# Earlier announcements, fills on another queue and a later rank pick in a graph attention kernel

### What is the reference?

```python
h = jnp.maximum(_layernorm(x, axis=-1), 0.0)
edge_h = jnp.concatenate([h[src], edge_embed], axis=1)
edge_m = jnp.einsum('ef,of->eo', edge_h, a)
powers = -jax.nn.leaky_relu(edge_m @ a_2[0], negative_slope=0.2)
edge_e = jnp.exp(powers)
e_rowsum = segment_sum(edge_e, src, num_segments=6250)
e_rowsum = where(e_rowsum == 0.0, 1e-12, e_rowsum)
h_prime = segment_sum(edge_e[:, None] * edge_m, src, num_segments=6250)
out = x + h_prime / e_rowsum[:, None]
```

### What does the change do?

SyncE announces a group as soon as group g-12 is scattered (`LEAD` is 5), in place of g-8. The five fills 3 to 7 go from SyncE's queue to ScalarE's, one after every second feed. VectorE picks the ranks after four of the eight edge dots, in place of before them. Group 1 is loaded before the place rows are waited for. The final x is loaded before the last loads of groups.

```diff
--- before.py
+++ after.py
@@ -65,6 +65,7 @@
 
 FETCH = 5
 AHEAD = 3
+LEAD = RG - 2
 PLACE_BUFS = 4
 BLOCKS = -(-TILES // P)
 
@@ -113,7 +114,10 @@
 
     hi = g0 + n - 1
     assert not any(g0 < g <= hi for g in FIRST_GROUP)
-    if n > 2:
+    if g0 < RG:
+        for g in range(g0, hi):
+            feed_group(g, chunk_of(g0))
+    elif n > 2:
         with engine.Fori(g0, hi) as g:
             feed_group(g, chunk_of(g0))
     elif n == 2:
@@ -352,6 +356,9 @@
             return feed_g[:, bass.ds(slot, 1), :].rearrange("p g (u r) -> p (g u) r", r=ROW)
 
         FILL_AHEAD = 8
+        fill_chunk = [c for c in range(len(CHUNKS)) for _ in range(CHUNKS[c] + 1)]
+
+        HEAD_FILLS, EARLY_FILLS = 2, range(CHUNKS[0] + 1, STEP_ROUND[2])
         for c in range(1, len(CHUNKS)):
             for r in range(FIRST[c], FIRST[c] + CHUNKS[c]):
                 assert r >= ROUNDS - 2 or r + FILL_AHEAD >= STEP_ROUND[c] + CHUNKS[c] + 1
@@ -385,13 +392,11 @@
                 sp.dma_start(ordered_g[bass.ds(r * RG, RG), :, :].rearrange("g p r -> p g r"),
                              empty[:, :, :].to_broadcast([P, RG, GT * ROW])).then_inc(filled[c], 16)
 
-            fill_chunk = [c for c in range(len(CHUNKS)) for _ in range(CHUNKS[c] + 1)]
-
             load(0, 0, 0)
+            load(1, 1, 1)
             sp.wait_ge(place_stored, 32)
             for k in range(AHEAD):
                 load_places(k, k)
-            load(1, 1, 1)
 
             def pass_on(r, k, first, last=False):
 
@@ -406,24 +411,28 @@
                     sp.wait_ge(place_hot_done, g + AHEAD - PLACE_BUFS + 1)
                 load_places(g + AHEAD, (k + AHEAD) % RG)
 
-            fills = 2
-            while fills < CHUNKS[0] + 1:
+            for fills in range(HEAD_FILLS, CHUNKS[0] + 1):
                 fill(fills, 0)
-                fills += 1
             pass_on(0, 0, True)
+            fills = EARLY_FILLS[-1] + 1
             for k in range(2, RG):
                 load(k, k, k)
             load(RG, RG, 0)
             for k in range(1, RG):
                 pass_on(0, k, True)
                 load(RG + k, RG + k, k)
-                if k % 2 == 1:
-                    fill(fills, fill_chunk[fills])
-                    fills += 1
+
+            def pass_ahead(r, k):
+
+                k = k + LEAD
+                pass_on(r + k // RG, k % RG, False, last=isinstance(r, int) and r + k // RG == ROUNDS - 1)
+
+            for k in range(LEAD):
+                pass_on(1, k, False)
             for k in range(RG):
-                pass_on(1, k, False)
                 sp.wait_ge(scattered[k], 16 * GT)
                 load(2 * RG + k, k, k)
+                pass_ahead(1, k)
                 if fills < FILL_AHEAD + 2:
                     fill(fills, fill_chunk[fills])
                     fills += 1
@@ -433,9 +442,9 @@
                 if c is not None:
                     fill(r + FILL_AHEAD, c)
                 for k in range(RG):
-                    pass_on(r, k, False)
                     sp.wait_ge(scattered[k], 16 * GT * r)
                     load((r + 1) * RG + k, ((r + 1) % 2) * RG + k, k)
+                    pass_ahead(r, k)
 
             for c in [*range(1, len(CHUNKS)), None]:
                 rounds = [r for r in range(2, ROUNDS - 2) if (fill_chunk + [None] * FILL_AHEAD)[r + FILL_AHEAD] == c]
@@ -445,9 +454,13 @@
                 else:
                     with sp.Fori(rounds[0], rounds[-1] + 1) as r:
                         later_round(r, c)
+            sp.wait_ge(leaky_done, LAST_OVER + 1)
+            sp.wait_ge(dest_done, LAST_OVER + 1)
+            for dst, part in x_windows(fin_x):
+                sp.dma_start(dst, part).then_inc(final_loaded, 16)
+            own = self_part.rearrange("p (w r) -> p w r", r=ROW)
             r = ROUNDS - 2
             for k in range(RG):
-                pass_on(r, k, False)
                 sp.wait_ge(scattered[k], 16 * GT * r)
                 slot = ((r + 1) % 2) * RG + k
                 if k < RG - 1:
@@ -461,12 +474,8 @@
                     sp.wait_ge(load_sem[k], 16 * (r + 2))
                     sp.dma_start(last[0:TAIL, LAST_FULL, 0:FEAT], edge_attr[COLS * P:EDGES, :]).then_inc(load_sem[k], 16)
                     sp.wait_ge(load_sem[k], 16 * (r + 3))
-            sp.wait_ge(leaky_done, LAST_OVER + 1)
-            sp.wait_ge(dest_done, LAST_OVER + 1)
-            for dst, part in x_windows(fin_x):
-                sp.dma_start(dst, part).then_inc(final_loaded, 16)
-            own = self_part.rearrange("p (w r) -> p w r", r=ROW)
-            for k in range(RG):
+                pass_ahead(r, k)
+            for k in range(LEAD, RG):
                 pass_on(ROUNDS - 1, k, False, last=True)
 
             def start_chunk(c):
@@ -614,9 +623,13 @@
             act.copy(bank(CONSTS, ZERO, 1), score_parts[:, 0, 0:1]).then_inc(consts_done, 1)
 
             act.wait_ge(place_stored, 32)
-            for r in range(2):
+            def fill(r):
+
                 act.dma_start(ordered_g[r * RG:(r + 1) * RG, :, :].rearrange("g p r -> p g r"),
-                              empty[:, :, :].to_broadcast([P, RG, GT * ROW])).then_inc(filled[0], 16)
+                              empty[:, :, :].to_broadcast([P, RG, GT * ROW])).then_inc(filled[fill_chunk[r]], 16)
+
+            for r in range(HEAD_FILLS):
+                fill(r)
 
             def node_relu():
 
@@ -677,6 +690,8 @@
                     scale_rows(g - 1)
                 if isinstance(g, int) and g == GROUPS - 1:
                     scale_rows(g)
+                if isinstance(g, int) and g % 2 == 0 and 2 <= g <= 2 * len(EARLY_FILLS):
+                    fill(EARLY_FILLS[g // 2 - 1])
 
             def read_back(S, k):
 
@@ -1104,10 +1119,10 @@
 
             def rank_rows(g, u):
 
-                if u == 0:
+                if u == 4:
                     dve.wait_ge(rank_picked, g + 1)
                     dve.tensor_reduce(bits[:, 0, :].bitcast(F32), row_parts[:, :, :], axis=AX_X, op=ALU.add).then_inc(rank_summed, 1)
-                elif u == 2:
+                elif u == 5:
 
                     low, mid = (P - 1).bit_length(), (GT - 1).bit_length()
                     dve.wait_ge(rank_summed, g + 1)
@@ -1116,43 +1131,46 @@
                                       ALU.logical_shift_left).then_inc(row_bits, 1)
                     dve.tensor_scalar(bits[:, 3, :], bits[:, 0, :], low, GT - 1, ALU.arith_shift_right,
                                       ALU.bitwise_and).then_inc(row_bits, 1)
-                elif u == 4:
+                elif u == 6:
                     dve.wait_ge(row_bits, 4 * g + 3)
                     dve.tensor_tensor(bits[:, 1, :], bits[:, 1, :], bits[:, 2, :], ALU.bitwise_or).then_inc(row_bits, 1)
-                elif u == 5:
+                elif u == 7:
                     dve.wait_ge(row_bits, 4 * g + 4)
                     dve.tensor_tensor(dest[:, bass.ds((g % SLOTS) * GT, GT)], bits[:, 1, :], bits[:, 3, :],
                                       ALU.bitwise_or).then_inc(dest_done, 1)
 
-            def start_ranks(g):
+            def start_places(g):
 
                 dve.wait_ge(landed, g + 1)
                 dve.tensor_scalar(place_hot[:, :], place_rows[:, bass.ds(g % PLACE_BUFS, 1), :].rearrange("p a n -> p (a n)"),
                                   lane[:, :], None, ALU.is_equal).then_inc(place_hot_done, 1)
+
+            def pick_ranks(g):
 
                 dve.wait_ge(rank_ready, g + 1)
                 dve.tensor_tensor(row_parts[:, :, :], bank(SCORES, 0, GT * BUCKETS).rearrange("p (t w) -> p t w", w=BUCKETS),
                                   hots_ring[:, bass.ds(ring_slot(g), 1), :].rearrange("p a (t w) -> p (a t) w", w=BUCKETS),
                                   ALU.mult).then_inc(rank_picked, 1)
 
-            def start_dots(g, todo, c, part):
-
-                slot = g % SLOTS
-                for h in todo:
-                    make_hots(h, 1)
+            def edge_dot(g, u):
+
+                dve.scalar_tensor_tensor(out=junk[:, u, :],
+                                         in0=feed[:, bass.ds(((g % SLOTS) * GT + u) * ROW, FEAT)],
+                                         scalar=1.0, in1=bank(CONSTS, EDGE_W, FEAT), op0=ALU.mult, op1=ALU.mult,
+                                         accum_out=chosen[:, u, BUCKETS:BUCKETS + 1]).then_inc(edge_dots, 1)
+
+            def start_group(g, todo=(), c=None, part=None):
+
+                start_places(g)
                 for u in range(GT):
-                    dve.scalar_tensor_tensor(out=junk[:, u, :],
-                                             in0=feed[:, bass.ds((slot * GT + u) * ROW, FEAT)],
-                                             scalar=1.0, in1=bank(CONSTS, EDGE_W, FEAT), op0=ALU.mult, op1=ALU.mult,
-                                             accum_out=chosen[:, u, BUCKETS:BUCKETS + 1]).then_inc(edge_dots, 1)
+                    if u == GT // 2:
+                        for h in todo:
```

(17 more changed lines are left out.)

### What did one profiled run look like?

How to read it: one execution, slowest core, us unless ns; L and a number is a source line. 1 busy time by engine, 2 the same in 40 slices (tenths; PEclk the granted TensorE clock), 3 DMA queues, 4 the chain that set the end, 5 groups by cost and what they waited for, 6 DMA issues and landing times.

```text
span 1130.8 us, 23197 instructions
## 1 busy us (share of the span) xinstructions
PE 738.1 (65%) x6015; PEld 538.1 (48%) x6016; DVE 808.1 (71%) x3424; ACT 565.7 (50%) x1772; POOL 769.3 (68%) x825
## 2 busy tenths in 40 slices
PE   2254454826777765456776468665887757879996
PEld 1122223625656423235653246533666645668886
DVE  7676667838878887777667776675767737767797
ACT  4333112835666223245653236623665654678875
POOL 2167767677777777777777777777777777777102
PEclk9555555967888655556876568865878878899999
DMA  9999999797894748689794767945777787499834
GB/s 324 374 368 362 371 360 326 200 390 255 276 343 141 272 114 260 200 271 312 243 338 138 267 207 227 357 138 176 244 258 228 236 249 222 128 338 301 271 120 114
DMA packets 203883, 291.68 MB, mean 258 GB/s; under 512 B 19271, under 2 KB 144422, under 8 KB 203654
## 3 DMA queue, kind: packets, MB, share of 16 engines
q1 hardware_dynamic: 158116, 159.86, 44.9%
q10 hardware_dynamic: 20642, 77.72, 20.0%
q0 software_dynamic: 25024, 52.90, 13.2%
HBM read 158.94 MB, written 131.47 MB: 257 GB/s over the span
## 4 chain that ended last, share of the span: by engine, by line
POOL 46%; issue 18%; PE 12%; SPq 7%; DVE 7%; ACT 1%; DMA 1%; DVEq 1%; POOLq 0%; ACTq 0%
POOL ordered_rows L562 46%; PE psum L908 8%; SPq L385 4%; SPq L370 2%; DVE junk L1144 2%; PE psum L819 1%; PE psum L951 1%; SPq L467 1%; PE psum L814 1%; DVE acc L1218 1%; DVE row_parts L1134 1%; DMA feed<-in_edge_attr 1%; ACT feed L669 1%; DVE hots L1249 1%; DVE bits L1109 0%
## 5 line engine op out<-in xcount | busy, mean ns | idle before, releaser
L562 POOL DMA_INDIRECT ordered_rows<-feed,dest x782 | 752.9, 963 | 290.7 <-issue 242.9
L908 PE MATMUL psum<-back,hots 128*128 128x129 f32 x2128 | 335.2, 318 | 21.6 <-DVE hots L1249 12.2
L908 PEld LDWEIGHTS psum<-back,hots 128*128 128x128 f32 x2128 | 300.9, 223 | 57.8 <-issue 56.0
L715 ACT ACTIVATE apart<-lanes,back 128x128 bf16<-128x128 bf16 x504 | 161.4, 389 | 243.8 <-PE psum L908 213.3
L669 ACT ACTIVATE feed<-feed 128x128 f32<-128x128 f32 (+1 forms) x784 | 239.7, 388 | 1.8 <-issue 0.3
L1144 DVE SCALAR_TENSOR_TENSOR junk<-feed,psum 128x128 bf16<-128x128 f32 x784 | 199.0, 280 | 0.8 <-DVE group_rows L996 0.6
L814 PE MATMUL psum<-base_parts,pick 64*128 64x400 bf16 x196 | 70.3, 451 | 142.9 <-DVE chosen L1162 138.6
L868 PE MATMUL psum<-score_parts,place_hot 128*128 128x50 bf16 x2352 | 94.0, 200 | 89.6 <-DVE place_hot L1130 33.5
L661 ACT ACTIVATE feed<-leaky 128x8 f32<-128x8 f32 (+2 forms) x98 | 20.4, 208 | 262.8 <-DVE leaky L1176 262.8
L868 PEld LDWEIGHTS psum<-score_parts,place_hot 128*128 128x128 bf16 x2352 | 88.0, 107 | 109.7 <-issue 57.2
L1130 DVE TENSOR_SCALAR place_hot<-place_rows,lane 128x1024 bf16<-128x1024 bf16 (+1 forms) x98 | 50.6, 516 | 101.5 <-SPq L401 99.1
(11 more groups left out here) (157 smaller groups left out, 692.9 us busy)
## 6 DMA issues: line engine op xcount, KB each, us to landing
back<-ordered_rows ACTq DMA_DIRECT2D x123, 528.0 KB, 5.6
ordered_rows<-empty SPq DMA_DIRECT2D x17, 3696.0 KB, 18.2
feed<-in_edge_attr SPq DMA_DIRECT2D x97, 512.0 KB, 5.6
place_rows<-places SPq DMA_DIRECT2D x98, 256.0 KB, 6.1
ordered_rows<-feed,dest POOLq DMA_INDIRECT x782
ordered_rows<-empty ACTq DMA_DIRECT2D x2, 3696.0 KB, 21.8
back<-ordered_rows SPq DMA_DIRECT2D x10, 528.0 KB, 4.0
self_part<-acc ACTq DMA_DIRECT2D x1, 3234.0 KB, 15.4
```

Source lines behind the costliest of these rows:

```text
L562: pool.indirect_dma_start(out=ordered, out_offset=bass.IndirectOffsetOnAxis(ap=dest[:, n:n + 1], axis=0), in_=feed[:, n * ROW:(n + 1) * RO ...
L715: act.activation(apart[:, v * P:(v + 1) * P], lanes[:, :], ACT.Abs, bias=tags[:, u, PLACE:PLACE + 1], scale=-1.0).then_inc(apart_done, 1)
L908: last = pe.matmul(psum[:, bass.ds(outs[u], FEAT + 1)], hots[:, hot_buffer(k) * GT + u, :], back[:, n:n + FEAT + 1], start=False, stop=u = ...
```

### How fast was the old version?

| what | value |
|---|---|
| time, median of 3 | 1133.52 us (1131.58 to 1133.78) |
| the profiled execution, its own time | 1132.5 us |
| its span | 1130.8 us |
| GpSimd busy | 769.3 us (68%) |
| VectorE busy | 808.1 us (71%) |
| TensorE busy | 738.1 us (65%) |
| ScalarE busy | 565.7 us (50%) |
| DMA, mean over the span | 258 GB/s |
| SyncE waits for scatters before loads, L364 | 346.3 us in 41 waits |
| VectorE waits for announcements, L1130 | 99.1 us in 31 waits |
| VectorE waits for ranks, L1134 | 80.4 us in 63 waits |
| GpSimd waits for scaled rows, L562 | 47.8 us in 10 waits, the longest 40.6 us |

### Faster or slower?

Change in run time: -1.7%.

| | before | after |
|---|---|---|
| time, median | 1133.43 us (1131.58 to 1133.78, 4 runs) | 1114.26 us (1113.6 to 1114.7, 4 runs) |
| ratio, 95% interval | | 0.9834 [0.9817, 0.9851] |
| span of the profiled execution | 1130.8 us | 1111.8 us |
| first and last scatter start | 50.0 and 1052.1 us | 50.5 and 1042.4 us |
| from the last scatter's start to the end | 78.7 us | 69.4 us |

The last two rows split the 19.0 us of span: 9.7 us lie in front of GpSimd's last scatter, 9.3 us behind it.

The account below looks back on a forecast made before the run. GpSimd was taken to bound the kernel up to about 913 us, then a path through SyncE's late announcements, with GpSimd capping the gain. The sum was 1133.5 - 9 (end) - 5 (stalls) = 1119 us, range 1107 to 1131 us.

Parts of the forecast that it names:

- 14 us of stalls: GpSimd's 782 scatters: about 988 us at its pace, 1003 us taken, so its later stalls are worth about 14 us.
- up to 913 us: GpSimd bounds the kernel up to about 913 us; behind that another path, through SyncE and VectorE, sets the end.
- a wait of 16.6 us: VectorE stands still until 934 us for SyncE's last seven announcements; announcing five ahead makes the 16.6 us vanish.
- cap the gain at 9 us: End of the kernel: GpSimd's last scatter lets the steps end at about 1094 us in place of 1103 us.
- it counted 42 us: Behind the last scatter's start: 1.3 us its own, 4.2 to land, about 4 to read back, 14 steps of 2.3 us.
- the 5 us: Ahead of the end: fills off SyncE's queue and group 1's earlier load give back 5 of GpSimd's 14 us of stalls.
- perhaps 1 us a group: VectorE's loop: picking ranks between the dots takes out a wait for ranks, perhaps 1 us a group.
- The rival: ScalarE held up some 10 us per fill, GpSimd's stalls grow 20 us, about 1140 us; slower by over 0.2%: 0.09.

### Why was the prediction right?

**Main cause.** The change is worth 19 us (1133.43 to 1114.26 us, ratio 0.9834), in two nearly equal parts. Some 9 us are the end of the kernel: SyncE no longer issues the final copy of x (10.35 us of its time) ahead of the last seven announcements. With that order alone changed, the kernel before took 1124.8 in place of 1134.1 us. With that order and the late announcements put back into the changed kernel, it took 1126.8 us. Some 10 us are mostly GpSimd's stalls in the first 300 us, which the earlier announcements and, once these are there, the fills on ScalarE's queue took away: its last scatter starts at 1042.4 in place of 1052.1 us.

**What bounds the kernel.** The prediction held that GpSimd's scatters set the pace, one per 1.265 us, and that 14 us of stalls were all that could be had there. Right in the pace and in the size: the changed kernel has the same 782 scatters at the same pace, with 4 us of stalls. That GpSimd bounds the kernel up to 913 us holds only from about 204 us on. Ahead of that, the chain of waits of the kernel before runs through SyncE: of the 90 us from 60 to 150 us, its issues of fills hold 44% and those of place rows 30%. And in the changed kernel GpSimd's margin is thin: at 616 us it started a scatter at the moment at which the rows were ready.

**The end.** It said that the last announcements set the end by a wait of 16.6 us, and that GpSimd would cap the gain at 9 us. Right in path and size: 78.7 us lay behind the last scatter's start before and 69.4 us after, a difference of 9.3 us. From that start to the last step it counted 42 us, and the trace has 41.0 us. Idle time of 10.4 us put into VectorE's queue ahead of the last steps cost 10.3 us in the kernel before and nothing in the changed one; 11.6 us put into GpSimd's queue cost the changed one 14 us. The prediction gave the credit to announcing groups five ahead; loading the final x earlier was enough.

**The stalls.** It counted 5 us, "because loads no longer queue behind 3.7 MB fills". The last scatter came 9.7 us earlier, twice that, and the reason was half right. What a long issue held back was the announcement behind it: in the kernel before, SyncE issued a fill for 9.92 us until 154.5 us, VectorE got group 11 only then, and GpSimd stood still for 5.25 us ahead of that group's rows. The fills moved to ScalarE alone gained nothing (1137.2 against 1134.1 us): SyncE came sooner to its own next fills and stood 19.75 us in one of them. The earlier announcements alone, fills left where they were, brought the last scatter to 1047.8 us, 4.3 us earlier. Both together brought it to 1042.4 us; with everything but the moved fills it was 1048.3 us and the kernel took 1118.7 us, against 1113.7 us for the changed kernel beside it. SyncE announces and issues in one program, so a long issue holds back whatever announcement follows; announced far ahead, a group is known before the jam. The prediction counted the earlier announcements for the end alone, and put them at nothing here. This undersized term is why 1114 and not the 1119 us of the forecast came out, inside its range.

**The early load of group 1.** It was counted as part of the 5 us. It gave nothing that can be measured: without it the changed kernel took 1114.2 us, with it 1113.7 us beside that, and the stall behind the first group was 4.2 us without it and 3.7 and 4.4 us in two executions with it.

**The later rank pick.** Picking the ranks between the edge dots was put at "perhaps 1 us a group". That fits where VectorE's loop was on the path: alone it gave 6.1 us, and all of the gain lay behind the last scatter. In the changed kernel it gives nothing that can be measured (1114.1 us without it), because GpSimd caps the end, as the prediction said.

**The other side.** The rival was that ScalarE would be held up 10 us at each fill, as SyncE was. It was not: an issue took 0.38 to 0.45 us in the changed kernel. SyncE's long issues are found behind loads and other fills of its own queue; ScalarE's queue held little but these fills at the time. That this is the reason is a reading of the traces; no run was made to test it.

**What stays open.** With the fills alone moved, 83.5 us lay behind the last scatter against 78.7 us, with a ratio of 1.0022 [1.0003, 1.0042]. SyncE's issue of the final x ended at 941.1 in place of 934.3 us in that kernel, and with it the last announcements came later; why it took 14.06 in place of 10.35 us is not shown. Nor was it settled whether the remaining stall can go, 3.7 us between the first and the second group, which is in the kernel before too (4.8 us).

### What carries over to other kernels?

An engine that issues DMAs and also passes on "it has landed" does both in one order, so ask of each large issue which announcement stands behind it; moving five loads ahead of the last announcements gave half of this gain, and showed as VectorE's wait for SyncE beside a 10 us issue. Price a part by what else holds the path: the later rank pick was worth 6 us alone and nothing in company, the moved fills nothing alone and 5 us in company. A little idle time put on purpose into one engine's queue tells in a single run whether the end waits for that engine at that place; it says nothing of how thin the margin is elsewhere.

### What did the runs show of the hardware?

**The time of an issue did not follow the size of the transfer.** The same 3.7 MB fill took 0.38 to 0.47 us to issue on ScalarE, from 60 us on, and up to 19.75 us on SyncE, whose queue held loads and fills already; in the changed kernel SyncE issued such a fill in 1.3 us at 145 us, and in the kernel before in 0.38 us at 437 us, when no other fill was near. A load of place rows, only 256 KB, held SyncE for 10.03 us at 97 us in the kernel before. How much a queue takes before an issue is held up was not measured. The Trainium skill, "DMA: Bandwidth & Descriptors", section "Issuing engines are not separate DMA queues", says that issuing from several engines saves only the sequencer's time to initiate, "which is usually small relative to the DMA itself". The trace agrees that the engines are shared (the DMA share from 150 to 175 us was 1.00 in the kernel before, with the fills on SyncE's queue, and 1.02 with five of them moved to ScalarE's), but here the initiating time was up to 19.75 us, as long as such a fill takes to land (a median of 16.0 to 19.9 us on SyncE's queue, over all kernels), and what stood behind it in SyncE's program waited too.

**The granted TensorE clock of the first 200 us changed from run to run, and the time did not follow it.** These are the lines of the page (granted clock in tenths, 40 slices) of two profiled executions of the changed kernel:

```profile
PEclk9999999968887655557975699567888998579999
```

```profile
PEclk9655555867886655557975589667878888679999
```

The first ran at or near 2.4 GHz through the first eight slices (222 us) and took 1113.6 us; the second fell in the second slice, stayed at or near 1.2 GHz up to the seventh, and took 1113.3 us. The kernel before happened to be traced with the low clock and the changed one with the high, which looks like a cause and is none: of the changed kernel's first four runs the one with a mean clock of 0.811 took 1113.6 us, the three with 0.733 to 0.738 took 1114.2 to 1114.7 us. The program was the same in both, so nothing in its text says why the clock fell in one.
